# Grouped attention with three product buffers per engine and a new order of the value products

## The diff under test

Each of the two engines gets three product buffers instead of two, in one running order over all groups (`order4`, `slot4`, `used4`); their space comes from the ring of projected groups, which shrinks from four places to three. The value product of piece 3 goes from VectorE to GpSimd. Value products are written in the order query, head, key, component, with the component innermost: the probability is repeated over the four components innermost, the values are kept as (head, key, component), and VectorE's sum over the keys reads with a step of four numbers. ScalarE's copy of keys and values becomes two copies. TensorE's output products take the two halves of the rows in turn, after the sums of piece 1, where they stood half by half in two places. (The first layers of the program are the same in both.)

```diff
 GROUPS = 2 * G4
 
-RING_D = (("q", 0), ("q", 2), ("v", 3), ("q", 4), ("q", 6))
-RING_P = (("v", 0), ("q", 1), ("v", 1), ("v", 2), ("q", 3), ("v", 4), ("v", 5), ("q", 5), ("v", 6), ("v", 7), ("q", 7))
+RING_D = (("q", 0), ("q", 2), ("q", 4), ("q", 6))
+RING_P = (("v", 0), ("q", 1), ("v", 1), ("v", 2), ("q", 3), ("v", 3), ("v", 4), ("v", 5), ("q", 5), ("v", 6), ("v", 7), ("q", 7))
 QK_D, QK_P = [u for x, u in RING_D if x == "q"], [u for x, u in RING_P if x == "q"]
 PV_D, PV_P = [u for x, u in RING_D if x == "v"], [u for x, u in RING_P if x == "v"]
+SLOTS4 = {RING_D: 3, RING_P: 3}
 FF = 704
 QB = 16
 MASKED = -1e30
...
         take = lay(0)
         w4, wo4 = take(2, 4 * D), take(4, D)
         hT4 = take(2, KD, I4, 2, R4)
-        prodD, prodP = take(2, 2, 64, I4), take(2, 2, 64, I4)
+        prods = take(4, 2, 64, I4)
         sc4 = take(I4, C4, I4)
 
         sm4, o4, ow4 = take(8, 2, C4), take(8, 2, 64), take(8, 2, 64)
         mx4 = take(I4, C4)
         oT4 = take(4, 2, 8, 16)
         st4, mv4, rs4 = take(B, 6), take(B, 2), take(B, 2)
-        h4 = prodD.rearrange("p a b c d -> p (a b c d)").rearrange("p (s d) -> p s d", s=16)[:, 0:B]
+        h4 = prods[:, 0:2].rearrange("p a b c d -> p (a b c d)").rearrange("p (s d) -> p s d", s=16)[:, 0:B]
         XG = X[:].rearrange("p (q b h) g d -> p q b h g d", q=2, b=2)
-        QK = F[:].rearrange("p two t s d -> p (two t s d)").rearrange("p (g z n) -> p g z n", g=G4, z=4)
+        F_flat = F[:].rearrange("p two t s d -> p (two t s d)")
+        QK = F_flat[:, 0:H4 * 4 * 4 * D].rearrange("p (g z n) -> p g z n", g=H4, z=4)
+        spare = F_flat[:, H4 * 4 * 4 * D:].rearrange("p (a i e j) -> p a i e j", a=2, i=2, j=I4)
+        prodD, prodP = ([prods[:, 2 * a], prods[:, 2 * a + 1], spare[:, a]] for a in range(2))
         w4_raw = arena[:, ROT_AT:ROT_AT + 2 * 4 * D].rearrange("p (k n) -> p k n", k=KD)
 
 
...
         def product4(n, u):
 
             if u in QK_D:
-                return prodD, RING_D.index(("q", u)) % 2, (s4_qD, 4 * n + (QK_D.index(u) + 1))
-            return prodP, RING_P.index(("q", u)) % 2, (s4_qP, 4 * n + (QK_P.index(u) + 1))
+                return prodD, slot4(RING_D, "q", n, u), (s4_qD, len(QK_D) * n + (QK_D.index(u) + 1))
+            return prodP, slot4(RING_P, "q", n, u), (s4_qP, len(QK_P) * n + (QK_P.index(u) + 1))
 
         def value4(n, u):
 
             if u in PV_D:
-                return prodD, RING_D.index(("v", u)) % 2, (s4_vD, len(PV_D) * n + (PV_D.index(u) + 1))
-            return prodP, RING_P.index(("v", u)) % 2, (s4_vP, len(PV_P) * n + (PV_P.index(u) + 1))
-
-        def used4(ring, n, A, V, k):
-
-
-            def before(at, A, V):
-                return [x for x in ring[:at] if (A if x[0] == "q" else V) and (ring.index(x) - k) % 2 == 0]
-
-            mine, step = before(k, A, V), n
-            if not mine:
-                if isinstance(n, int) and n == 0:
-                    return None
-                mine, step = before(len(ring), True, not isinstance(n, int) or n > 1), n - 1
-            kind, u = mine[-1]
-            return (s4_s, 8 * step + (u + 1)) if kind == "q" else (s4_o, 8 * step + (u + 1 - 8))
+                return prodD, slot4(RING_D, "v", n, u), (s4_vD, len(PV_D) * n + (PV_D.index(u) + 1))
+            return prodP, slot4(RING_P, "v", n, u), (s4_vP, len(PV_P) * n + (PV_P.index(u) + 1))
+
+        def order4(ring):
+
+            return [(kind, n if kind == "q" else n - 1, u) for n in range(GROUPS + 1) for kind, u in ring
+                    if (n < GROUPS if kind == "q" else n > 0)]
+
+        def slot4(ring, kind, n, u):
+
+            return order4(ring).index((kind, n, u)) % SLOTS4[ring]
+
+        def used4(ring, kind, n, u):
+
+
+            k = order4(ring).index((kind, n, u)) - SLOTS4[ring]
+            if k < 0:
+                return None
+            kind, n, u = order4(ring)[k]
+            return (s4_s, 8 * n + (u + 1)) if kind == "q" else (s4_o, 8 * n + (u + 1))
 
         def even_q4(n):
 
...
 
         def products_qk(eng, ring, prod, ready, n, A, V, u):
 
-            use = used4(ring, n, A, V, ring.index(("q", u)))
+            use = used4(ring, "q", n, u)
             if use is not None:
                 hold(eng, *use, held)
-            at, I, pos = ring.index(("q", u)) % 2, slice(2 * u, 2 * u + 2), n % G4
+            at, I, pos = slot4(ring, "q", n, u), slice(2 * u, 2 * u + 2), n % H4
             if ring is RING_D:
                 qs = even_q4(n)[:, u // 2]
             else:
                 qs = QK[:, pos, 0].rearrange("p (i e) -> p i e", e=64)[:, I]
             ks = QK[:, pos, 1].rearrange("p (e j) -> p e j", j=I4)
-            eng.tensor_tensor(prod[:, at], qs.unsqueeze(3).broadcast_to([P, 2, 64, I4]),
+            eng.tensor_tensor(prod[at], qs.unsqueeze(3).broadcast_to([P, 2, 64, I4]),
                               ks.unsqueeze(1).broadcast_to([P, 2, 64, I4]), ALU.mult).then_inc(ready, 1)
 
         def products_pv(eng, ring, prod, ready, n, A, V, u):
 
-            use = used4(ring, n, A, V, ring.index(("v", u)))
+            use = used4(ring, "v", n - 1, u)
             if use is not None:
                 eng.wait_ge(*use)
             hold(eng, s4_e, 8 * (n - 1) + (u + 1), held)
-            at, pos = ring.index(("v", u)) % 2, (n - 1) % G4
+            at, pos = slot4(ring, "v", n - 1, u), (n - 1) % H4
             ps = sc4[:, 2 * u:2 * u + 2].rearrange("p i c j -> p i (c j)")
-            vs = QK[:, pos, 2].rearrange("p (d x) -> p d x", d=D4)
-            eng.tensor_tensor(prod[:, at].rearrange("p i (d c) j -> p i d (c j)", d=D4),
-                              ps.unsqueeze(2).broadcast_to([P, 2, D4, C4 * I4]),
-                              vs.unsqueeze(1).broadcast_to([P, 2, D4, C4 * I4]), ALU.mult).then_inc(ready, 1)
+            vs = QK[:, pos, 2].rearrange("p (x d) -> p x d", d=D4)
+            eng.tensor_tensor(prod[at].rearrange("p i (x m) j -> p i x (m j)", x=C4).rearrange(
+                                  "p i c (j d) -> p i (c j) d", d=D4),
+                              ps.unsqueeze(3).broadcast_to([P, 2, C4 * I4, D4]),
+                              vs.unsqueeze(1).broadcast_to([P, 2, C4 * I4, D4]), ALU.mult).then_inc(ready, 1)
 
         block = ctx.enter_context(nc.Block())
 
...
                 pe.wait_ge(*ready)
                 if at_least(8 * n + u, 2):
                     pe.wait_ge(s4_sub, 8 * n + (u - 1))
-                by_d = src[:, at].rearrange("p i (d c) j -> p d i (c j)", d=D4)
+                by_d = src[at].rearrange("p i (d c) j -> p d i (c j)", d=D4)
                 for d in range(D4):
                     mm = pe.matmul(bank[u % 2][:].rearrange("p (i x) -> p i x", i=2), ident[:], by_d[:, d],
                                    start=d == 0, stop=d == D4 - 1)
...
                                       ow4[:, a].rearrange("p h e -> p (h e)"), ident[:])
                 mm.then_inc(s4_ops, 1)
 
-            def out4(n, half):
+            def out4(n):
 
                 pe.wait_ge(s4_oT, n + 1)
-                lanes = slice(64 * half, 64 * half + 64)
                 for bb in range(2):
                     for r in range(4):
-                        mm = pe.matmul(bank[4 + half][:, bb * D:(bb + 1) * D],
-                                       oT4[lanes, r, bb].rearrange("p i r -> p (i r)"), wo4[lanes, r],
-                                       start=r == 0, stop=r == 3)
-                mm.then_inc(s4_y, 1)
+                        for half in range(2):
+                            lanes = slice(64 * half, 64 * half + 64)
+                            mm = pe.matmul(bank[4 + half][:, bb * D:(bb + 1) * D],
+                                           oT4[lanes, r, bb].rearrange("p i r -> p (i r)"), wo4[lanes, r],
+                                           start=r == 0, stop=r == 3)
+                            if bb == 1 and r == 3:
+                                mm.then_inc(s4_y, 1)
 
             def s4(n, A, C, W):
                 if C:
...
                     sums4(n, 0)
                 if W:
                     project4(n + 1, 1)
-                if C:
-                    out4(n - 2, 0)
                 if A:
                     sums4(n, 1)
+                if C:
+                    out4(n - 2)
                 if W:
                     project4(n + 1, 2)
-                if C:
-                    out4(n - 2, 1)
                 for u, ws in ((2, (3,)), (3, (4,)), (4, (5,)), (5, (6,)), (6, (7,)), (7, ())):
                     if A:
                         sums4(n, u)
...
             def keep4(m, v):
 
                 act.wait_ge(s4_w, 8 * m + (v + 1))
-                if at_least(m, G4):
-                    act.wait_ge(s4_ow, m - (G4 - 1))
+                if m >= H4:
+                    act.wait_ge(s4_ow, m - (H4 - 1))
                 src = bank[6 + v % 2][:].rearrange("p (i z e) -> p i z e", i=2, z=4)
                 if v % 2 == 0:
                     if v == 0 and m >= 2:
```

(21 more changed lines are left out.)

## What the kernel has to compute

```python
def shp(t):
    return t.reshape(B * G, H, -1, HD).swapaxes(1, 2)
...
scores = q @ k.swapaxes(-2, -1) * scale          # HD = 4 components
attn = jax.nn.softmax(scores, axis=-1)
o = (attn @ v).swapaxes(1, 2).reshape(B, S, dim)
return o * w.reshape(B, S, dim) @ w_out
```

## Where the time went without the edit

| | |
|---|---|
| profiled execution | 2624.05 us, span 2622.2 us |
| grouped attention, loop over groups | from about 1868 to 2310 us of the span |
| busy over the span: TensorE / VectorE / GpSimd / ScalarE | 2426.3 / 1740.1 / 1580.7 / 1022.7 us |
| mean granted clock of TensorE | 0.961 of full speed |

### Profiler output for the unedited kernel

The page is one execution under the profiler, slowest core; times in us unless marked ns, Lnnn a source line. Parts: engine busy times, 40 slices in busy tenths (PEclk is TensorE's granted clock), DMA queues, the critical chain, the costliest instruction groups (busy, mean ns, idle before and its releaser), DMA issues.

```text
span 2622.2 us, 36548 instructions
## 1 busy us (share of the span) xinstructions
PE 2426.3 (93%) x10980; PEld 1495.6 (57%) x10980; DVE 1740.1 (66%) x3185; ACT 1022.7 (39%) x2701; POOL 1580.7 (60%) x1343
## 2 busy tenths in 40 slices
PE   7998999999969998999999879997988998669998
PEld 3554566666635554666666545555555555346665
DVE  4887777777723333777777623335688888868886
ACT  4764555565521112656565511114222221112232
POOL 4775877777721113877777611133588787747774
PEclk9999999999979999999999979998999999869999
DMA  4100000000010101000000010000000000000000
GB/s 145 37 0 11 10 11 8 10 8 8 8 61 19 29 30 54 10 10 8 10 8 6 8 44 25 28 20 0 1 0 1 0 1 35 0 1 16 16 13 19
DMA packets 53246, 47.98 MB, mean 18 GB/s; under 512 B 5864, under 2 KB 50608, under 8 KB 52400
## 3 DMA queue, kind: packets, MB, share of 16 engines
q1 hardware_dynamic: 53168, 47.03, 5.7%
HBM read 23.64 MB, written 6.55 MB: 12 GB/s over the span
## 4 chain that ended last, share of the span: by engine, by line
PE 72%; POOL 11%; issue 8%; DVE 5%; DMA 3%; ACT 1%; SPq 0%; POOLq 0%; DVEq 0%; ACTq 0%
PE bank L531 13%; PE bank L604 11%; PE bank L676 7%; PE bank L614 6%; PE bank L524 6%; PE bank L504 5%; PE bank L514 5%; PE bank L574 4%; POOL arena L305 3%; POOL arena L1679 3%; PE bank L453 3%; PE bank L485 2%; PE bank L536 2%; PE bank L663 2%; PE bank L696 2%
## 5 line engine op out<-in xcount | busy, mean ns | idle before, releaser
L1573 POOL TENSOR_TENSOR arena<-arena 128x512 f32<-128x512 f32 x256 | 265.9, 1040 | 195.2 <-DVE arena L1136 195.2
L531 PE MATMUL bank<-arena 128*128 128x512 f32 x768 | 375.0, 613 | 5.1 <-DVE arena L1177 4.2
L604 PE MATMUL bank<-arena 128*128 128x512 f32 (+1 forms) x704 | 324.1, 606 | 1.0 <-DVE F L1159 1.0
L305 POOL TENSOR_TENSOR arena<-arena,F 128x2048 f32<-128x2048 f32 x56 | 257.6, 4608 | 92.0 <-PE bank L676 82.1
L676 PE MATMUL bank<-arena,ident 128*128 128x512 f32 x512 | 243.7, 621 | 53.6 <-DVE arena L1317 27.3
L870 ACT ACTIVATE arena<-arena 128x256 f32<-128x256 f32 x512 | 255.9, 502 | 88.2 <-DVE arena L1131 87.2
L1125 DVE TENSOR_TENSOR arena<-bank,arena 128x512 f32<-128x512 f32 x256 | 175.0, 684 | 129.2 <-PE bank L504 129.2
L1246 DVE SCALAR_TENSOR_TENSOR arena<-bank,arena 128x512 f32<-128x512 f32 x96 | 71.7, 748 | 255.4 <-ACT arena L934 255.4
L934 ACT ACTIVATE arena<-bank,arena 128x512 f32<-128x512 f32 x96 | 65.9, 686 | 432.1 <-PE bank L604 432.1
L604 PEld LDWEIGHTS bank<-arena 128*128 128x128 f32 (+1 forms) x704 | 134.3, 193 | 146.2 <-issue 139.8
L531 PEld LDWEIGHTS bank<-arena 128*128 128x128 f32 x768 | 138.9, 194 | 130.8 <-issue 126.1
(11 more groups left out here) (173 smaller groups left out, 4931.8 us busy)
## 6 DMA issues: line engine op xcount, KB each, us to landing
X<-in_x SPq DMA_DIRECT2D x8, 512.0 KB, 3.9
arena<-F SPq DMA_DIRECT2D x64, 64.0 KB
arena<-F SPq DMA_DIRECT2D x16, 256.0 KB
out<-X SPq DMA_DIRECT2D x8, 512.0 KB, 2.9
arena<-F SPq DMA_DIRECT2D x64, 63.5 KB
arena<-F SPq DMA_DIRECT2D x16, 254.0 KB
arena<-in_wqkv SPq DMA_DIRECT2D x2, 1536.0 KB, 6.7
arena<-in_w SPq DMA_DIRECT2D x2, 1386.0 KB, 7.3
```

The costliest lines, as they stand in the source:

```text
L305: eng.tensor_tensor(prod[:, at].rearrange("p i (d c) j -> p i d (c j)", d=D4), ps.unsqueeze(2).broadcast_to([P, 2, D4, C4 * I4]), vs.unsqu ...
L531: mm = pe.matmul(dst, s2_hT[:, k], wqkv[:, k, lo:lo + 512], start=k == 0, stop=k == KD - 1)
L604: mm = pe.matmul(bank[b + 2 * (j % 2)][0:n, :], w1[:, k, c:c + n], s3_hT[:, k], start=k == 0, stop=k == KD - 1)
L1573: pool.tensor_tensor(pr[:, p], pr[:, p], rsm[:, p].unsqueeze(2).broadcast_to([P, 2, 2 * P]), ALU.mult).then_inc(s2_nm, 1)
```

## Measured

The kernel now needs 0.54% more time.

The changed kernel takes 2635.33 us (median of five runs, 2633.62 to 2637.57) against 2621.44 us before (five runs, 2620.44 to 2621.51): a ratio of 1.0054, 95% interval 1.004 to 1.0069. It is slower by about 14 us. The profiled execution has a span of 2635.7 us against 2622.2.

The account below looks back on a forecast made before the run. The loop over eight groups, about 54 us each with TensorE nearest its limit, was taken as the bound; 5 us less over seven groups gives 35, with the last pass about 37 together: 2585 us, range 2555 to 2675.

Parts of the forecast that it names:

- The failed step: Group loop: TensorE, GpSimd and VectorE each need 43 to 46 us per group after the change, giving 49 per group.
- the other side: VectorE's reduction, reading every fourth number, slows from 2280 ns to 3.8 to 4.5 us; kernel slower, chance 0.40.
- The length of a group: Loop over eight groups in grouped attention: about 54 us per group before the change, 49 after.
- The price of the other side: VectorE's slower reductions add 12 to 18 us per group; VectorE bounds at 55 to 61 us, kernel about 2665 us.
- The third buffer: Before GpSimd's 56 value products: most of 92.0 us idle goes; the last pass of products loses a few us more.
- The value product: On GpSimd: takes the query-key product's 3756 ns against 4608; about 45 us per group even with an eighth value product.
- The output products: On TensorE: alternating halves, sixteen records take 2.28 us against 3.72; 2.9 us less per group, to about 46.
- The favourable sum: VectorE's reduction keeps its 2280 ns: 5 us less per group, together about 37 us saved; faster 0.53.

## Afterwards

### Why the prediction was wrong

**The main cause.** VectorE's sum over the keys reads every fourth number in the new order and takes 3.85 us instead of 2.28 us for the same 2048 numbers. Eight sums per group add 12.6 us, and VectorE loses one product of 2.28 us. VectorE was busy for 47 to 48 us of a group of 56.7 us; now it is busy for 58.7 us, and a group takes 59.8 us. With the sum alone reading adjacent numbers, and all else as after the change, the kernel took 2561.23 us: the step costs 74 us, and the rest of the change brings 61 (2622.04 - 2561.23, before and this kernel on the same chip). These are two parts of one difference, 13.9 us, and no second proof of it; the 0.6 us missing is what the kernel before differed by between the two sets of runs.

**The failed step.** The forecast, 2585 us, said that all three engines would need 43 to 46 us per group. For that it left VectorE's sum at 2280 ns in its new access pattern: it put the cost of the step at nothing, and no row supported that. The runs showed 3850 ns, and VectorE at 58.7 us. GpSimd came out as forecast, at 45.6 us. TensorE came out so in the kernel whose sum reads adjacent numbers, with 46.7 us per group at a granted clock of 1.00; after the change it was busy for 50.9 us of 60, at a mean granted clock of 0.94.

The forecast also named the other side, that the sum slows as ScalarE's scattered copy does, and gave it 0.40. That copy (605 against 367 ns for the same 256 numbers) was a row of the same trace, of the kernel before, and showed a wide step costing time; none of the rows read showed a step costing nothing. It should have carried the larger chance. That its factor, 1.65, came so close to the sum's 1.69 is not shown to be more than luck: the copy writes, on another engine, with a step of 64 bytes. The Trainium skill, "Advanced Engine Details and Errata", section "SBUF Cachelines", says that it takes "at least two hits on a cacheline to absorb SRAM access latency", with lines of 16 bytes. The runs agree for VectorE: two numbers per 16 bytes cost 2276 ns, one cost 3850, a factor of 1.69. That the latency is the reason, no run here shows.

**The length of a group.** The forecast counted from 54 us per group, the width of the window it had read. VectorE's multiplications by the gate, one per group, lie 56.7 us apart in the kernel before. This term was too small by 2.7 us, and it bears on both sides.

**The price of the other side.** It was put at about 2665 us, with VectorE at 55 to 61 us per group and a little waiting besides. The sum's 3.8 to 4.5 us was right at its lower end, VectorE's 58.7 us fell inside, and the three buffers left it only about 1 us of waiting per group. But 59.8 us is 3.1 us more than 56.7, where it is 5.8 more than 54: 7 x 3.1 = 22 us, and the last multiplication by the gate does start 22.2 us later. Beyond that the stage gave some back at its end: the last output products, which nothing hides, took 6.18 us where they took 12.48.

**The third buffer.** It was to remove most of the 92.0 us that GpSimd idled before its value products. In the measured kernel GpSimd still idles there for 114 us (91.5 + 22.7), now behind VectorE's sums and the next group's copies. Even with the sum reading adjacent numbers it idles 59 us (47.4 + 11.8), 44.8 of them behind ScalarE's copies for the next group: much of the wait for a buffer became a wait for something else. With the value products in the old order and everything else kept, it idles 46.3 us and is the bound at 50.6 of 53 us.

**The value product.** Forecast at 3.76 us by the query-key product, it took 3.87; 4.61 before. The gain is real on GpSimd, but buys nothing while VectorE sets the group.

**The output products.** Forecast to save 2.9 us of TensorE per group, they save 3.7: both halves take 3.72 us together where each took 3.72 alone. The Trainium skill, "TensorEngine Tiling (Array Packing)", section "Tiling Modes", says that such tiles work independently; the 3.72 us agree.

**The favourable sum.** Had the sum stayed at 2.28 us, the forecast would have been too cautious: the kernel with adjacent numbers took 2561.23 us, 61 us less than before, where the forecast had 37. (That kernel leaves out the sum over the keys, so it shows a price and is no kernel to use.) Its group of 50.6 us is longer than the 49 forecast, but 6 us shorter than the real 56.7. In the traces 45 us of the gain lie between the first and the last multiplication by the gate (341.6 us against 387.1), 10 us before the first and about 7 behind the last, where the output products took 5.18 us for 12.48. That the kernel with the old order of the value products took 2585.66 us, nearly the number forecast, is chance: there GpSimd's product stays at 4.53 us and GpSimd is the bound.

### What to carry to other kernels

When a change moves work into a better layout for the writer, price the reader of that layout by its innermost step: here the writer gained 0.7 us per product and the reader lost 1.57. Where three engines are within a few microseconds of each other, the engine whose instruction gets longer can become the bound at once, and what the others gain turns into waiting, as it did here. Look for the nearest row with the same kind of step, on any engine, before giving an unseen access pattern its old time. And take the length of a repeated step from two starts of the same instruction, not from the width of a window: here 54 us stood for 56.7.

### What the runs showed of the hardware

VectorE's sum of 2048 float32 numbers in SBUF, 16 to a sum, takes 2276 ns with adjacent numbers, 2276 with a step of two, and 3777 to 3850 with a step of four; larger steps were not tried. GpSimd's product of 2048 numbers takes 3.69 us in the query-key product, where one operand repeats over 16 numbers innermost, 3.87 in the new value product, where one repeats over 4, and 4.53 in the old one, where neither repeats innermost. TensorE's products on 64 rows, alternating between the two halves, take half the time: 32 records in 3.72 us against 16 in 3.72.
